# A graph network's head: edge lists and node rows load first on a queue of their own, and weight folding and query rows move into the attention pass

## What was changed

The first part now only loads. SyncE issues the weights. ScalarE issues, from the moment that the last node block and the lists are cleared, the three edge lists and then all node rows in two large DMAs (before, SyncE issued the lists behind the weights, and SyncE and ScalarE issued the node rows in 49 DMAs in the third part). The weights that are to be folded go into a stretch of `ring` that neither the lists nor the attention pass use. The folding, with its matmuls and copies, moves to the start of the attention pass, ahead of TensorE's and VectorE's pipelines. The part that made the query rows is gone: the attention pass makes them in 13 groups of up to four blocks, two groups ahead of the pipeline and one in each of its first 11 units, with one bank for the turned rows and one for the products; GpSimd's copy of x falls away, as TensorE reads the blocks at constant addresses. For that the first 16 units of the attention pass, not 8, are written out ahead of the loop.

Removed fold and query-row code is that of the kernel above and is cut here.

```diff
--- before.py
+++ after.py
@@ -23,6 +23,7 @@
 UNIT = 4
 RING = 4
 LONG_RING = 8
+GROUPS_PEEL = 4
 ROW1 = HEADS * HZ + HEADS
 WIDE1 = ROW1 + HEADS + D
 OWN1 = 2 * HEADS + D
@@ -340,7 +341,7 @@
                         last.then_inc(ranked, 1)
 
 
-def build_graph(nc, g, K, x):
+def build_graph(nc, g, K):
 
 
 
@@ -365,20 +366,6 @@
         block = ctx.enter_context(nc.Block())
         half = NT // 2
         arrays = [dst_f, src_f, rel_f, end_f, start_f]
-
-        def load_nodes(eng, first, last):
-            with eng.Fori(first, last) as b:
-                eng.dma_start(K.x[:, bass.ds(b, 1), :].rearrange("p a d -> p (a d)"),
-                              x[bass.ds(b * P, P), :]).then_inc(K.x_loaded, 16)
-
-        @block.sync
-        def _(sp):
-            load_nodes(sp, 0, NB // 2)
-
-        @block.scalar
-        def _(act):
-            load_nodes(act, NB // 2, NB - 1)
-            act.dma_start(K.x[0:g.tail, NB - 1, :], x[(NB - 1) * P:g.nodes, :]).then_inc(K.x_loaded, 16)
 
         @block.gpsimd
         def _(pool):
@@ -485,47 +472,52 @@
                 last.then_inc(table_ready, 1)
 
 
-def load_and_fold(nc, g, K, W):
+def fold_inputs(g, K):
+
+    flat = K.ring[:, :, :].rearrange("p b d -> p (b d)")
+    at = 3 * g.groups * P
+    names = ("wq", "wk", "wv", "wo", "w1", "gin1", "gin2")
+    parts = {n: flat[:, at + j * P:at + (j + 1) * P] for j, n in enumerate(names)}
+    at += len(names) * P
+    parts["skip_b"] = flat[0:1, at:at + D]
+    parts["att"] = flat[:, at + D:at + D + 2 * HEADS]
+    parts["eta"] = flat[:, at + D + 2 * HEADS:at + D + 2 * HEADS + 1]
+    return parts
+
+
+def load_all(nc, g, K, W):
 
     with ExitStack() as ctx:
-        M = Memory(nc, ctx, K, "fold")
+        M = Memory(nc, ctx, K, "load")
         part_no = M.sb("part_no", [P, 1], I32)
         col_no = M.sb("col_no", [P, P], I32)
-        wq, wk, wv, wo = (M.sb(n, [P, P]) for n in ("wq", "wk", "wv", "wo"))
-        wo_t = M.sb("wo_t", [P, P])
-        w1, w1_t, att = M.sb("w1", [P, P]), M.sb("w1_t", [P, P]), M.sb("att", [P, 2 * HEADS])
-        gin1, gin2 = M.sb("gin1", [P, P]), M.sb("gin2", [P, P])
-        skip_b = M.sb("skip_b", [1, D])
-        eta = M.sb("eta", [P, 1])
-        zeroed, iotas, loaded = M.sem("zeroed"), M.sem("iotas"), M.sem("loaded")
-        chain, ident_ready = M.sem("chain"), M.sem("ident_ready")
-        turned, turned_out, folded, folded_out = M.sem("turned"), M.sem("turned_out"), M.sem("folded"), M.sem("folded_out")
-        loads = [0]
+        F = fold_inputs(g, K)
+        zeroed, iotas, chain = M.sem("zeroed"), M.sem("iotas"), M.sem("chain")
         lists = edge_rows(g, K)
         block = ctx.enter_context(nc.Block())
 
         @block.sync
         def _(sp):
             def load(out, in_):
-                loads[0] += 16
-                sp.dma_start(out, in_).then_inc(loaded, 16)
+                K.weights += 16
+                sp.dma_start(out, in_).then_inc(K.weights_loaded, 16)
 
             row = lambda v: v.rearrange("(a d) -> a d", a=1)
-            sp.wait_ge(zeroed, 1)
-            for t, n in ((wq, "L0_gnn_Wq"), (wk, "L0_gnn_Wk"), (wv, "L0_gnn_Wv"), (wo, "L0_gnn_Wo"), (w1, "L1_gnn_W"),
-                         (gin1, "L2_gnn_W1"), (gin2, "L2_gnn_W2")):
-                load(t[:, :], W[n])
+            sp.wait_ge(zeroed, 2)
+            for t, n in (("wq", "L0_gnn_Wq"), ("wk", "L0_gnn_Wk"), ("wv", "L0_gnn_Wv"), ("wo", "L0_gnn_Wo"),
+                         ("w1", "L1_gnn_W"), ("gin1", "L2_gnn_W1"), ("gin2", "L2_gnn_W2")):
+                load(F[t], W[n])
...
@@ -535,15 +527,22 @@
                 load(t[:, 0:REL, :], W[n].rearrange("r c o -> c r o"))
                 load(t[:, REL, :], W[m])
 
+        @block.scalar
+        def _(act):
             G, whole = g.groups, (g.groups - 1) * P * P
             full, rest = (g.edges // P) % P, g.edges % P
+            act.wait_ge(zeroed, 1)
             for into, n in zip(lists, ("dst", "src", "edge_type_8")):
-                sp.dma_start(into[:, 0:G - 1, :],
-                             W[n][0:whole].rearrange("(g r c) -> r g c", r=P, c=P)).then_inc(K.lists_loaded, 16)
-                sp.dma_start(into[0:full, G - 1, :],
-                             W[n][whole:whole + full * P].rearrange("(r c) -> r c", c=P)).then_inc(K.lists_loaded, 16)
-                sp.dma_start(into[full:full + 1, G - 1, 0:rest],
-                             W[n][whole + full * P:g.edges].rearrange("(r c) -> r c", r=1)).then_inc(K.lists_loaded, 16)
+                act.dma_start(into[:, 0:G - 1, :],
+                              W[n][0:whole].rearrange("(g r c) -> r g c", r=P, c=P)).then_inc(K.lists_loaded, 16)
+                act.dma_start(into[0:full, G - 1, :],
+                              W[n][whole:whole + full * P].rearrange("(r c) -> r c", c=P)).then_inc(K.lists_loaded, 16)
+                act.dma_start(into[full:full + 1, G - 1, 0:rest],
+                              W[n][whole + full * P:g.edges].rearrange("(r c) -> r c", r=1)).then_inc(K.lists_loaded, 16)
+            whole = (g.blocks - 1) * P
+            act.dma_start(K.x[:, 0:g.blocks - 1, :],
+                          W["x"][0:whole, :].rearrange("(b p) d -> p b d", p=P)).then_inc(K.x_loaded, 16)
+            act.dma_start(K.x[0:g.tail, g.blocks - 1, :], W["x"][whole:g.nodes, :]).then_inc(K.x_loaded, 16)
 
         @block.gpsimd
         def _(pool):
@@ -552,112 +551,22 @@
 
         @block.vector
         def _(dve):
-            nc.vector.memset(K.x[:, g.blocks - 1, :], 0.0)
             for t, value in zip(lists, (NO_NODE, 0, 0)):
                 nc.vector.memset(t[:, g.groups - 1, :], value)
+            nc.vector.memset(K.x[:, g.blocks - 1, :], 0.0).then_inc(zeroed, 1)
             nc.vector.memset(K.w1[:, :], 0.0)
             nc.vector.memset(K.b1[:, :, :], 0.0).then_inc(chain, 1)
             nc.vector.memset(K.ones[:, :], 1.0)
             nc.vector.memset(K.eps[:, :], LN_EPS)
             dve.wait_ge(chain, 1)
             nc.vector.memset(K.b1[:, 0, 0:HEADS * HZ].rearrange("p (h z) -> p h z", h=HEADS)[:, :, HC], 1.0)
-            nc.vector.memset(att[:, :], 0.0).then_inc(zeroed, 1)
+            nc.vector.memset(F["att"], 0.0).then_inc(zeroed, 1)
             dve.wait_ge(iotas, 2)
             nc.vector.tensor_copy(K.col[:, :], col_no[:, :])
             nc.vector.tensor_copy(K.part[:, :], part_no[:, :]).then_inc(chain, 1)
             dve.wait_ge(chain, 2)
-            nc.vector.tensor_scalar(K.ident[:, :], K.col[:, :], K.part[:, :], None,
-                                    ALU.is_equal).then_inc(ident_ready, 1)
+            nc.vector.tensor_scalar(K.ident[:, :], K.col[:, :], K.part[:, :], None, ALU.is_equal)
             nc.vector.tensor_scalar(K.ident_b[:, :], K.col[:, :], K.part[:, :], None, ALU.is_equal)
-            dve.wait_ge(loaded, loads[0])
-            nc.vector.tensor_copy(K.w1[:, 0:HEADS * HZ].rearrange("p (h z) -> p h z", h=HEADS)[:, :, 0:HC],
...
-def query_rows(nc, g, K):
-
...
 def blk(t, u, n, start=0):
@@ -731,6 +640,14 @@
         bank_q, bank_s = K.bank[2:4], K.bank[4:6]
         N = g.units
         opened = M.sem("opened")
+        groups = -(-g.blocks // UNIT)
+        x_t = M.sb("x_t", [P, 2, UNIT, P])
+        x_turned, x_turned_out, own_made, own_out = (M.sem(n) for n in ("x_turned", "x_turned_out", "own_made", "own_out"))
+        group = lambda n: range(n * UNIT, min(g.blocks, (n + 1) * UNIT))
+        F = fold_inputs(g, K)
+        wo_t, w1_t = M.sb("wo_t", [P, P]), M.sb("w1_t", [P, P])
+        fold_turned, fold_turned_out, folded, folded_out, biases = (
+            M.sem(n) for n in ("fold_turned", "fold_turned_out", "folded", "folded_out", "biases"))
         block = ctx.enter_context(nc.Block())
 
         @block.gpsimd
@@ -740,6 +657,18 @@
 
         @block.scalar
         def _(act):
+            def copy_group(n):
+
+                act.wait_ge(x_turned, n + 1)
+                if n >= 2:
+                    act.wait_ge(own_made, n - 1)
+                w = len(group(n))
+                nc.scalar.copy(x_t[:, n % 2, 0:w, :], view(K.bank[6])[:, 0:w, :]).then_inc(x_turned_out, 1)
+
+            def copy_groups(u):
+                if isinstance(u.i, int) and u.at() + 2 < groups:
+                    copy_group(u.at() + 2)
+
             def copy_turned(u):
                 after(act, turned, u)
                 after(act, query_ready, u, 2)
@@ -750,11 +679,41 @@
                 after(act, gated_ready, u, 2)
                 nc.scalar.activation(gate[:, u.s % 2, :], logit[:, u.s % 2, :], ACT.Sigmoid).then_inc(gate_ready, 1)
 
-            pipeline(act, N, RING, 3, stages(N, (0, stage_rows(nc, act, K, g, K.src_row, staged, gathered)),
-                                             (2, copy_turned), (3, sigmoid)))
+            rows = stage_rows(nc, act, K, g, K.src_row, staged, gathered)
+            for n in range(RING):
+                rows(Step(0, n, RING))
+            for n in range(2):
+                copy_group(n)
```

(152 more changed lines are left out.)

1 line of the change is left out of this document (removed).

## The computation

```python
def _L0_gnn_ref(x, edge_index, Wq, Wk, Wv, Wo, bo, gamma, beta):
    src, dst = (edge_index[0], edge_index[1])
    q = x[dst] @ Wq.T
    k = x[src] @ Wk.T
    v = x[src] @ Wv.T
    logits = jnp.sum(q * k, axis=-1, keepdims=True) / np.sqrt(D)
    msg = jax.nn.sigmoid(logits) * v
    agg = jax.ops.segment_sum(msg, dst, num_segments=N)
    out = agg @ Wo.T + bo
    h = x + out
    ...
    return (h - mu) * jax.lax.rsqrt(var + LN_EPS) * gamma + beta

# in reference(...)
    x = _layernorm(x + _L0_gnn_ref(x, edge_index, L0_gnn_Wq, ...), axis=-1)
    x = _layernorm(x + _L1_gnn_ref(x, edge_index, L1_gnn_W, ...), axis=-1)   # attention with softmax, 4 heads
    x = _layernorm(x + _L2_gnn_ref(x, edge_index, L2_gnn_W1, ...), axis=-1)  # sums of neighbours, two dense layers
    x = _layernorm(x + _L3_gnn_ref(x, edge_index, edge_type_8, ...), axis=-1) # two passes with 8 relations
```

## The kernel as it stood

| | |
|---|---|
| time, median of three runs | 6783.67 us (6780.18 to 6786.62) |
| span of the profiled execution, first to last instruction | 6767.1 us |
| busy in that span | PE 3537.4, DVE 3691.6, ACT 1152.5, POOL 4376.6 us |
| gathers of the attention pass, x880 | 859.0 us busy, mean 976 ns; 272.7 us idle ahead of them |
| query rows (VectorE's copies to `own`) | from 80.85 to 110.3 us; ScalarE loads a table for its copy ahead of them, 1.28 us |
| mean granted TensorE clock | 0.588 |

### Its profile

One profiled execution on the slowest core, in us unless ns is written; L12 is line 12 of the kernel. 1 busy time (PEld: TensorE's weight loads), 2 busy tenths in 40 slices (PEclk: granted clock), 3 DMA queues, 4 the chain that ended last, 5 costly groups with the idle time before them and its releaser, 6 DMA issues. The chain is left out here.

```text
span 6767.1 us, 109403 instructions
## 1 busy us (share of the span) xinstructions
PE 3537.4 (52%) x21488; PEld 2848.1 (42%) x21489; DVE 3691.6 (55%) x13730; ACT 1152.5 (17%) x5044; POOL 4376.6 (65%) x4850
## 2 busy tenths in 40 slices
PE   5666666876666666604444446644444484444441
PEld 4555555545555555503333334433333343333331
DVE  5666666668888888883333335633333343333334
ACT  1111111343333333310000003300000020000000
POOL 3777777455555555427777775577777707777773
PEclk8777777655555555555555556755555585555555
DMA  2212222111111111102222222322222242222221
GB/s 57 52 51 52 51 51 51 28 39 44 44 43 44 42 44 43 37 21 53 52 53 52 52 53 87 113 52 52 53 53 53 53 159 52 53 52 53 52 53 42
DMA packets 191195, 362.22 MB, mean 54 GB/s; under 512 B 76257, under 2 KB 108020, under 8 KB 190964
## 3 DMA queue, kind: packets, MB, share of 16 engines
q0 software_dynamic: 140800, 292.24, 17.5%
q1 hardware_dynamic: 46460, 66.24, 2.7%
q10 hardware_dynamic: 3704, 1.63, 0.1%
HBM read 298.61 MB, written 61.20 MB: 53 GB/s over the span
## 5 line engine op out<-in xcount | busy, mean ns | idle before, releaser
L876 PE MATMUL bank<-ring,member 128*128 128x128 f32 x5280 | 1362.2, 440 | 2127.1 <-DVE member L712 893.9
L832 DVE TENSOR_TENSOR acc<-acc,bank 128x128 f32 x3520 | 1004.4, 285 | 2177.5 <-PE bank L876 1800.2
L876 PEld LDWEIGHTS bank<-ring,member 128*128 128x128 f32 x5280 | 1175.4, 328 | 2313.7 <-issue 1516.4
L703 POOL DMA_INDIRECT ring<-rel_table,row_numbers x1760 | 1663.2, 945 | 696.6 <-issue 449.2
L703 POOL DMA_INDIRECT ring<-soft_table,row_numbers x880 | 839.6, 954 | 592.3 <-ACT row_numbers L683 372.4
L703 POOL DMA_INDIRECT ring<-in_x,row_numbers x880 | 859.0, 976 | 272.7 <-issue 257.8
L703 POOL DMA_INDIRECT ring<-gin_table,row_numbers x880 | 831.1, 944 | 273.2 <-issue 222.5
L712 DVE TENSOR_TENSOR member<-col,node 128x512 f32<-128x512 f32 x880 | 606.6, 690 | 40.9 <-issue 39.9
L1050 PE MATMUL bank<-soft_message,member 128*128 128x132 f32 x1760 | 464.1, 445 | 14.3 <-DVE acc L1191 12.9
L683 ACT COPY row_numbers<-rel_row 128x4 int32 (+1 forms) x440 | 84.5, 193 | 2089.9 <-DMA ring<-rel_table,row_numbers 2080.4
L1050 PEld LDWEIGHTS bank<-soft_message,member 128*128 128x128 f32 x1760 | 400.5, 330 | 81.4 <-DVE acc L1191 68.6
(11 more groups left out here) (254 smaller groups left out, 5455.3 us busy)
## 6 DMA issues: line engine op xcount, KB each, us to landing
ring<-rel_table,row_numbers POOLq DMA_INDIRECT x1760
rel_table<-gin_nodes_rows SPq DMA_DIRECT2D x49, 512.0 KB, 2.6
rel_table<-rel_nodes_rows SPq DMA_DIRECT2D x49, 512.0 KB, 2.6
ring<-in_x,row_numbers POOLq DMA_INDIRECT x880
ring<-soft_table,row_numbers POOLq DMA_INDIRECT x880
ring<-gin_table,row_numbers POOLq DMA_INDIRECT x880
soft_table<-attn_nodes_rows SPq DMA_DIRECT2D x49, 68.0 KB, 1.6
gin_table<-x_nodes SPq DMA_DIRECT2D x49, 64.0 KB, 1.5
```

Of the source, the lines that this page charges most:

```text
L703: pool.indirect_dma_start(out=K.ring[:, u.s * UNIT + k, 0:width], out_offset=None, in_=table, in_offset=bass.IndirectOffsetOnAxis(ap=K.row ...
L832: nc.vector.tensor_tensor(into, into, banks[u.s % 2][:, k * P:(k + 1) * P], ALU.add).then_inc(added, 1)
L876: last = nc.tensor.matmul(banks[u.s % 2][:, k * P:(k + 1) * P], K.member[:, u.s, k, :], K.ring[:, u.s * UNIT + k, 0:D], start=True, stop=True)
```

## Measured

The kernel needs nearly the same time, 0.47% more.

The changed kernel takes 6816.69 us (6807.52 to 6823.12, five runs) beside 6783.67 us: slower, ratio 1.0047, 95% interval 1.0036 to 1.0058. The forecast was 6760 us, faster. The profiled execution has a span of 6805.1 us, 38.0 us more than the trace before. That trace is of another execution than the timed ones: its span, 6767.1 us, is 13 us under the shortest of them (6780.18). So the two traces tell in which passes time was gained and lost, but some of the 38.0 us can belong to the executions and not to the change.

What follows compares the result with a forecast made beforehand. The kernel was taken as bound, where changed, by the head's chain and then GpSimd's gathers. Terms: -32 (query pass) - 4 (loads) + 6 (stall) + 7 (first 11 units) = -23 us, giving 6760 us, range 6744 to 6774.

Steps and rivals of the forecast that it cites:

- Later passes are not touched: Passes behind the attention pass: claimed untouched by the change, so no term of the sum was given to them.
- The query pass off the path: Head, item tables to first gather: without the query-row pass some 3 us remain, so gathers start 32 us earlier.
- 4 us by the loads: Head: lists on ScalarE's queue start the ordering check earlier; 4 us taken of a possible 9, small copies queueing behind node rows.
- What is given back: Start of the attention pass: GpSimd's stall of 6 us plus 7 us for query rows in the first 11 units.
- 6 us of stall at the full ring: Attention pass start: the ring holds 16 gathers, about 20 us; the first sum comes later, so GpSimd stalls 6 us.
- 7 us over 11 units: First 11 attention units also make query rows: 5.7 us a unit against 5.1 for four gathers, 7 us in all.
- the 9 us that were put down for them: Ahead of VectorE's attention pipeline: folding and the first two groups of query rows add some 9 us.
- forecast (5.7): First 11 attention units: TensorE's 3.3 us plus 2.4 us for four blocks of query rows, together 5.7 us a unit.
- The way to a slower time that the forecast named: Head and first 11 units: loads held back 8 us or more, waits 3 us each, about 6785 us; slower 0.04.

## Afterwards

### Why the prediction was wrong

**The main cause.** The change took GpSimd's copies of x out of the program, and they were the only copies that GpSimd executed ahead of its first gather (a gather is an indirect DMA that GpSimd issues for 128 rows). Without one, the median of all 4,400 gathers is longer, in every pass: 955 ns in place of 944 in the experiments, 958 in the changed kernel's trace. In the GIN pass (the gathers of the third layer) and the two relation passes (those of the fourth), which GpSimd's gathers bound, long ones became more frequent too, and these passes are 27.4, 21.0 and 18.3 us longer in the traces of the changed kernel and the kernel before. Adding one copy of 128 x 128 to the changed kernel, in GpSimd's idle time, gave 944 ns and 6743.4 us, where 49 semaphore increments instead gave 955 ns and 6789.4 us on the same chip: 45.9 us for one instruction, and 49.7 of the 52.0 us between the two traces lie in these three passes. The kernel before took 6765.7 us there, so with the copy the change is a gain of 0.33%. The place of the code is not the cause: 49 copies and 49 increments in programs of equal length gave 944 and 955 ns. Neither are the semaphore numbers, the loads or the other engines' longer programs: each of them alone, put into the kernel before, left the median at 944 to 945 ns.

**"Later passes are not touched" is the step that failed.** It was read from the diff. Their code is the same, but not what GpSimd had executed before. Nor does a later copy mend it. The changed kernel's GpSimd does copy from 1231.91 us on, in the node pass behind the attention pass,

```profile
1231.91 1.00 POOL L1456 COPY attn_nodes_z_in<-acc 128x128 f32<-128x128 f32 x4 [10.06 <-POOLq L1683]
```

49 times, and the median in the softmax, GIN and relation passes behind it is still 958 ns. In every kernel with 944 ns the copy came before the first gather. Four memsets and five index fills (iota) of GpSimd stand ahead of the first gather in the fast and in the slow kernels alike, so they do not do it; other operations in the copy's place were not tried. Why the copy does it is not shown by any run here. The Trainium skill ("GPSIMD Engine Reference", section "When to use GPSIMD") says that for such DMAs a pair of GpSimd's own cores generates the descriptors. The trace agrees as far as it goes, with GpSimd busy for 0.94 to 0.96 us for each gather. A state of these cores that a first copy sets and a first gather fixes would fit, but was not tested.

**The query pass off the path: right, slightly over.** The forecast was that the first gather starts 32 us earlier without the pass that made the query rows, and 4 us by the loads, 36 in all; it came 33.5 us earlier (112.19 to 78.69). With the query rows moved alone it came 31.3 us earlier. The loads on ScalarE's queue alone, with the fold where it was, made it 4.6 us later. The check on the edges started 3.2 us earlier, and not more, since SyncE's issues lasted until 25.5 us and not 21: one of them took 4.70 us and not 0.58 while the node rows loaded (4.71 with the loads alone moved, 0.58 with the query rows alone moved). And the small copies took 4.17 us to wait for and not 3.11.

**What is given back: right in kind, near in sum by luck, wrong in its parts.** It was put at 6 us of stall at the full ring and 7 us over 11 units, 13 in all. The fold and the first two query groups took the 9 us that were put down for them (VectorE's first mask came 14.8 us behind the first gather, and 5.7 before). But ahead of the first sum stand not two query groups but six, since four more go with the first units. So the sum came 33.4 us behind the first gather, not 26.6, and the stall was 13.7 us. The later units with a group took 5.73 us, as forecast (5.7); six of them were left behind the stall, with waits of some 2 us in all. GpSimd's waits sum to 15.6 us, and in the kernel with one copy, whose gathers have the old pace, the attention pass is 15.3 us longer (1141.7 us against 1126.4 in the kernel before with an unused semaphore added).

**A gain that was not forecast.** The softmax pass got 7.5 to 10.4 us shorter, mostly because VectorE's idle time behind its loop's branch fell, from 86.7 to 77.7 us over 24 turns, with other code ahead of the loop. Writing out eight more units in the attention pass of the kernel before gave 68.5 us, a softmax pass of 1394.0 us in place of 1413.5, and 6747.4 us against 6767.9, with no work removed. In each of these idle times the trace has two instruction loads of 8 KB, and one where the eight units were written out. The Trainium skill ("Runtime: NRT & Kernel Launch", section "Instruction fetch mechanics") says that a taken branch whose target is outside the window of code that is held makes the engine fetch it before it can go on. The loads in the idle time agree with that. Why the idle time varies from 2.9 to 3.6 us a turn is open: it does not go by the amount of code ahead of the loop.

**In sum** the forecast was -23 us. With the gathers' pace restored by one copy, 34.8 us are won up to the first gather (77.9 and not 112.7 us) and 15.3 given back in the attention pass: -19.5 us, and the softmax pass gives 8.3 more (1405.2 and not 1413.5; these traces are of two chips, beside that of the kernel with the unused semaphore). The timed difference is then -22.2 us (6765.7 to 6743.4); that it is so near the forecast is in part luck, as the softmax pass was no term of it. The pace of the gathers, which no term held either, makes that +23.7 us on the same chip (6789.4). On the first chip the change cost 33.0 us; the 9 us between are not traced to a cause.

The way to a slower time that the forecast named (ScalarE's issue and the small copies held back by 8 us, waits of 3 us in each of 11 units) did not happen. Its terms also do not give the 6785 us that were put to it: -32 + 8 + 6 + 33 is +15 us, or 6799.

### What to carry to other kernels

When an engine bounds most of the time with thousands of equal instructions, compare their median duration and step in both traces, pass by pass, before looking for a cause in the part that was edited: 11 ns on the median gather, and more long ones, outweighed a whole stage removed. If a change takes the last copy from GpSimd ahead of its indirect DMAs, try one small copy there in idle time. And a time that moves by 0.3% with nothing but code written out ahead of a loop says that a loop's turn is worth looking at by itself.

### What the runs showed of the hardware that was not expected

- A gather of 128 rows by GpSimd took 944 ns at the median (step 1249 ns) where GpSimd had executed a copy ahead of the first gather, and 955 to 958 ns (step 1260 to 1263 ns) where it had not, for the rest of the execution; 49 copies behind the first gather did not change it.
- One copy of 0.74 us ahead of the first gather was worth 45.9 us of 6789.4.
- The turn of one VectorE loop cost 3.6, 3.2 or 2.9 us of idle time (86.7, 77.7 and 68.5 us over 24 turns), with the same loop and other code ahead of it. Two 8 KB instruction loads start in each of these idle times in the first two kernels, and one in the third.
- The issue of one weight load by SyncE took 4.2 to 5.5 us in the six kernels in which ScalarE's node rows load beside it, and 0.58 us in the four in which they do not.
